# The first step's bias summed in four PSUM banks, with six of its 32 units on GpSimd

## Chip, cores and metric

The kernel runs on one core of one Trainium2 chip. The metric is the device time of one execution in microseconds (us), the median of the runs shown. The engines are named as in the profile: PE is TensorE's matmul and PEld its weight load, DVE is VectorE, ACT is ScalarE, POOL is GpSimd, SP is SyncE, which here only starts DMAs.

## The reference, cut to what matters

Four batches of 128 query rows attend, over four layers, to 2048 context rows each. One layer of the cross attention is

```
q = x Wq / sqrt(64) ; k = src Wk ; v = src Wv          (16 heads of 64)
hbias   = relu(dist[..., None] @ Wth + bth)            (32 units per element)
qs_bias = (hbias @ Wto + bto)[..., 0]                  (one 128 x 2048 bias for all heads)
w   = softmax(k.q + mask + qs_bias)
out = (w @ v) Wo
```

and a feed-forward block follows. `dist` is the same 128 x 2048 array per batch in every layer; the scalars Wth, bth, Wto and bto are the layer's own. Then come a causal self attention and a mixture of eight experts, which the change doesn't touch.

## The kernel before

One step is one (layer, batch) pair, 16 in all, layer by layer. A step takes its 16 heads one after the other in slots: PE makes the scores, DVE adds the bias and finds the maximum, ACT takes the exponential, POOL splits the result into two fp16 parts, DMA transposes them, and PE multiplies them with the context. Beside that, each step makes the bias of the step after it: ACT makes 64 half-wide units, DVE (and PE, for some) sums them in PSUM.

The first step's bias has no step before it, so the preparation (`prologue`) makes it, and that is where most of the change lies. The preparation does three things at once:

- It merges the weights. For each layer Wq with Wk, and Wv with Wo, become two 128 x 128 matrices per head. The layers are taken last first. Merged weights of a layer go to `w_score` and `w_value`, and from there to DRAM; layer 0 comes last, so its weights also stay where the first step reads them.
- It transposes the context (`ctx_n` to `ctx_t`, two fp16 parts), and POOL splits the untransposed context into two parts (`ctx_h`), which SP stores in DRAM.
- It sums the first bias: for unit k of 32, ACT makes `first_unit` = relu(side * Wth[k] + bth[k]), 128 x 2048, double-buffered, and DVE adds Wto[k] times it to `bias_sum` in SBUF. The mask is added after unit 4.

PE's share is a written list, `fills`, of 77 groups of products, each one PSUM bank wide: per layer six groups of weight transposes (`turn_w`), four of context transposes (`turn_c`) and eight of merges, then the transposed biases and rows (`turn_b`, `turn_x`) and three groups of first queries. Group n goes into bank n % 8, so PE waits until group n - 8 was emptied. ACT and DVE empty the groups between units of the bias: `due(n, k)` lets group n be emptied after unit k when 27 n < 77 (k - 3), some 2.9 groups a unit. A context or query group is emptied twice: ACT writes its upper part, then DVE subtracts that and writes the lower part. Of the other groups DVE empties those with n % 5 == 1 and ACT the rest. Each engine walks its own list in order, so a group that isn't ready holds back the units behind it.

SP's queue in the preparation is one list too: loads of `raw` weights and context, stores of merged weights (`store`, each waiting until its groups are emptied) and of context parts, in the order of the code. The preparation is a block of its own; all engines wait at its end for each other before the first step starts.

Of the kernel before, what the change touches and what calls it, by code (L numbers as in the profile page):

```python
# [8 lines left out]
ALU = mybir.AluOpType  # L9
# [4 lines left out]
T = 2048  # L14
# [95 lines left out]
def cross_attention(nc, a, top, mem, sem, sbuf, psum, g_):  # L110
# [100 lines left out]
    @block.sync  # L211
    def _(sp):
        def turn(kind, s, j, lower):

            if not lower and (kind != FIRST or j >= 4):
                sp.wait_ge(mixing, at(s, NH, j // 2 * 2 - 2))
            sp.wait_ge(lower_part if lower else upper_part, at(s, NH, j + 1))
            sp.dma_start_transpose(probs_t[:, (j // 2) % 2, lower, :, j % 2, :], part[:, j % 2, lower, :]).then_inc(
                (lower_turned if lower else upper_turned)[j % 2], 16)

        def body(kind, s, par):
            if kind != FIRST and (s - 1) % B == 0:

                lay = (s - 1) // B
                sp.wait_ge(small, small_count(kind, s, -1))
                sp.dma_start(wf1[:, :], a["L0_xattn_Wf1"][lay]).then_inc(ffn_in, 16)
                sp.dma_start(wf2[:, :, :], a["L0_xattn_Wf2"][lay].rearrange("(c p) d -> p c d", p=128)).then_inc(ffn_in, 16)
                sp.dma_start(bf2[:, :], a["L0_xattn_bf2"][lay:lay + 1, :]).then_inc(ffn_in, 16)
            if kind == MID and (s + 1) % B == 0:

                sp.wait_ge(small, small_count(kind, s, 0))
                sp.dma_start(w_score[:, :, :], score_dram[(s + 1) // B]).then_inc(w_score_in, 16)
            if s + 2 < STEPS:

                if kind != FIRST:
                    sp.wait_ge(unit_ready, at(s, UNITS, 0))
                sp.dma_start(side[:, par * T:(par + 1) * T], side_dram[(s + 2) % B]).then_inc(side_next, 16)
            for j in range(NH):
                turn(kind, s, j, 0)
                if j == 8 and s + 2 < STEPS:  # L240

                    sp.wait_ge(bias_added, at(s, UNITS, K + 1))
                    b2 = (s + 2) % B
                    sp.dma_start(mask[:, :], mask_dram[b2:b2 + 1, :].to_broadcast([128, T])).then_inc(mask_loaded, 16)
                if j == 3 and kind != FIRST and s % B == 0:

                    sp.wait_ge(small, small_count(kind, s, 3))
                    sp.dma_start(w_value[:, :, :], value_dram[s // B]).then_inc(w_value_in, 16)
                if j == 5 and kind != LAST:

                    if kind != FIRST:
                        sp.wait_ge(mixing, at(s, NH, 0))
                    sp.dma_start(ctx_h[:, 1 - par, :, :, :], parts_dram[(s + 1) % B]).then_inc(ctx_next, 16)
                turn(kind, s, j, 1)

        steps(body)
# [414 lines left out]
def prologue(nc, a, mem, sem, sbuf, psum, v):  # L671
# [12 lines left out]
    with ExitStack() as tmp:  # L684
        raw = sbuf(tmp, "raw", [128, 2, 4 * NH * HD])
        ctx_n = sbuf(tmp, "ctx_n", [128, NB, 128])
        bias_sum = sbuf(tmp, "bias_sum", [128, T])
        first_unit = sbuf(tmp, "first_unit", [128, 2, T])
        w_t = sbuf(tmp, "w_t", [128, 3, NH // 2, 128])
        bf1_rows = sbuf(tmp, "bf1_rows", [L * FC, 128])  # L690
        ps = psum(tmp, "ps_pro", [128, 8, 512])

        first_unit_ready, first_added = sem("first_unit_ready"), sem("first_added")
        filled = sem("filled")
        emptied_a, emptied_v = sem("emptied_a"), sem("emptied_v")
        x_in, gw_in, bf1_in = sem("x_in"), sem("gw_in"), sem("bf1_in")
# [3 lines left out]
        merged_out = sem("score_weights_out"), sem("value_weights_out")  # L700
        consts, parts_out = v["consts"], v["parts_out"]
        rows, powed, gw_own = sem("rows"), sem("powed"), sem("gw_own")
        mask_used = sem("mask_used")
        upper_ctx, lower_ctx = sem("upper_ctx"), sem("lower_ctx")
        uppers = sem("uppers")

        fills = []  # L710
        for i in range(L):
# [16 lines left out]
        def _(sp):  # L728
# [22 lines left out]
            for i in range(L):  # L751
                lay = L - 1 - i
                if i >= 2:
                    store(i - 2)

                    sp.wait_ge(filled, where[("merge", i - 2, 1, 3)] + 1)
                for w in range(3):
                    sp.dma_start(raw[:, i % 2, w * 1024:(w + 1) * 1024], weights[w][lay]).then_inc(raw_in[i % 2], 16)
                sp.dma_start(raw[:, i % 2, 3072:4096].rearrange("p (c d) -> p c d", d=128), wo_dram[lay]).then_inc(raw_in[i % 2], 16)
                if i >= 1:  # L760
                    sp.wait_ge(filled, where[("turn_c", i - 1, 0, 3)] + 1)
                    sp.wait_ge(lower_ctx, i)
                    sp.dma_start(parts_dram[B - i], ctx_h[:, 0, :, :, :]).then_inc(parts_out, 16)
                sp.dma_start(ctx_n[:, :, :], v["ctx_dram"][B - 1 - i]).then_inc(ctx_in, 16)
                if i == 1:

                    sp.wait_ge(mask_used, 1)
                    sp.dma_start(mask[:, :], v["mask_dram"][1:2, :].to_broadcast([128, T])).then_inc(mask_loaded, 16)
                    sp.dma_start(side[:, T:2 * T], v["side_dram"][1]).then_inc(side_in[1], 16)
            for i in (2, 3):  # L770
                store(i)
            sp.wait_ge(lower_ctx, B)
            sp.dma_start(parts_dram[0], ctx_h[:, 0, :, :, :]).then_inc(parts_out, 16)
            sp.wait_ge(parts_out, 16 * B)
            sp.wait_ge(side_in[1], 16)
            for w in range(2):
                sp.wait_ge(merged_out[w], 16 * L)

        @block.gpsimd
        def _(pool):  # L780
# [15 lines left out]
            def split_ctx(i):  # L796
# [5 lines left out]
                pool.wait_ge(upper_ctx, i + 1)  # L802
                pool.tensor_tensor(ctx_h[:, 0, 1, :, :], ctx_n[:, :, :], ctx_h[:, 0, 0, :, :], ALU.subtract).then_inc(lower_ctx, 1)

            pool.wait_ge(rows, 1)
            pool.tensor_tensor(rdev[:, :], dev[:, :], half[:, 1:2].to_broadcast([128, B]), ALU.pow).then_inc(powed, 1)
            add_bto(0)
            split_ctx(0)
            pool.wait_ge(rows, 2)
            pool.tensor_tensor(dev[:, 0:1], moments[:, 0, 1:2], half[:, 0:1], ALU.pow).then_inc(powed, 1)  # L810
            split_ctx(1)
            add_bto(1)
            for i in range(2, B):
                split_ctx(i)

        @block.tensor
        def _(pe):
            pe.wait_ge(consts, 6)
            for n, (what, i, w, c) in enumerate(fills):
                if n >= 8:  # L820
                    emptied(pe, n - 8)
                bank = ps[:, n % 8, :]
                if what == "turn_w":
                    if (w, c) == (0, 0):
                        pe.wait_ge(raw_in[i % 2], 64 * (i // 2 + 1))
# [39 lines left out]
        def empty(eng, n, vector):  # L865

            what, i, w, c = fills[n]
            bank = ps[:, n % 8, :]
            eng.wait_ge(filled, n + 1)
            scale = 1.0  # L870
            if what == "turn_w":
# [43 lines left out]
        def _(act):  # L915
# [1 line left out]
            act.wait_ge(side_in[0], 16)  # L917
            nf = 0
            for k in range(K):
                if k >= 2:  # L920

                    act.wait_ge(first_added, k - 1)
                act.activation(first_unit[:, k % 2, :], side[:, 0:T], ACT.Relu, scale=gw_all[:, k:k + 1],  # L923
                               bias=gw_all[:, K + k:K + k + 1]).then_inc(first_unit_ready, 1)
                while nf < len(mine[0]) and due(mine[0][nf], k):
                    empty(act, mine[0][nf], False)
                    nf += 1

        @block.vector
        def _(dve):  # L930
# [13 lines left out]
            dve.wait_ge(gw_in, 16 * (3 + L))  # L944

            wto = gw_all[:, :].rearrange("p (l n) -> p l n", l=L)[:, :, 2 * K:3 * K]
            own(dve.tensor_scalar(wto, wto, Q_UP, None, ALU.mult))
            nf = 0
            for k in range(K):
                dve.wait_ge(first_unit_ready, k + 1)  # L950
                if k == 0:
                    dve.tensor_scalar(bias_sum[:, :], first_unit[:, 0, :], gw_all[:, 2 * K:2 * K + 1], None, ALU.mult).then_inc(first_added, 1)
                else:
                    dve.wait_ge(first_added, k)
                    dve.scalar_tensor_tensor(out=bias[:, 0, :] if k == K - 1 else bias_sum[:, :], in0=first_unit[:, k % 2, :],  # L955
                                             scalar=gw_all[:, 2 * K + k:2 * K + k + 1], in1=bias_sum[:, :],
                                             op0=ALU.mult, op1=ALU.add).then_inc(first_added, 1)
                if k == 4:

                    dve.wait_ge(mask_ready, 1)  # L960
                    dve.wait_ge(first_added, k + 1)
                    dve.tensor_tensor(bias_sum[:, :], bias_sum[:, :], mask[:, :], ALU.add).then_inc(mask_used, 1)
                    dve.wait_ge(mask_used, 1)
                if k == 1:

                    dve.wait_ge(powed, 1)
# [12 lines left out]
                while nf < len(mine[1]) and due(mine[1][nf], k):  # L979
                    empty(dve, mine[1][nf], True)  # L980
                    nf += 1


def self_attention_and_experts(nc, a, out, top, mem, sem, sbuf, psum, v):
# [452 lines left out]
```

## Time and profile before

| what | value |
|---|---|
| median of 3 runs | 2358.31 us (2353.14 to 2364.09) |
| profiled execution: its own time | 2356.86 us |
| profiled execution: span from first to last instruction | 2355.1 us |
| mean granted TensorE clock | 0.944 of full |
| busy share of the span | PE 85%, DVE 86%, ACT 81%, POOL 73% |
| first instruction of the first step | 140.25 us |

The own time is that of the whole profiled execution, and the span lies within it. A busy share is an average over stages: the preparation is about 6% of the span, and what bounds it is read from rows of its own stretch. Where a matmul shows as busy, it may be waiting in the pipeline.

### The profile page before, as it was taken

What the parts mean: (1) busy time and instruction counts of PE and PEld (TensorE: products, weight loads), DVE (VectorE), ACT (ScalarE), POOL (GpSimd) and SP (SyncE); (2) the same over time, 40 slices, a digit from 0 to 9 for tenths busy, and PEclk for the clock granted to TensorE, in tenths of its full rate; (3) what the DMA queues carried; (4) which work ended last, traced back from release to release, by engine and by line L of the source; (5) the groups of instructions that cost most, each with busy time, mean ns of one, the idle gap of its engine ahead of it and who ended that gap; (6) DMA issues with size and microseconds to landing.
All of it is one profiled execution on the core that took longest, in us unless ns stands there. A gap on an engine that the chain in (4) does not pass through costs nothing. (4 is left out here: it accounts for less than half of the span.)

```text
span 2355.1 us, 34587 instructions
## 1 busy us (share of the span) xinstructions
PE 2006.6 (85%) x12337; PEld 1338.8 (57%) x12337; DVE 2029.1 (86%) x3335; ACT 1910.3 (81%) x2201; POOL 1723.4 (73%) x725
## 2 busy tenths in 40 slices
PE   3768988898988888898889898889889888988779
PEld 3735555555655555565555555555555555655666
DVE  6989999999999999999999999999999999952442
ACT  5878989898989898898989898989889898833153
POOL 3337879787878888787978787888878797898100
PEclk8679999999999999999999999999999999998789
DMA  6648888878888888888888887888788877787300
GB/s 221 233 124 165 161 155 159 154 153 179 155 163 173 159 170 154 166 165 164 157 170 153 171 153 147 171 168 169 153 181 154 174 136 152 135 154 142 81 1 6
DMA packets 1100895, 359.04 MB, mean 152 GB/s; under 512 B 1075310, under 2 KB 1087284, under 8 KB 1092404
## 3 DMA queue, kind: packets, MB, share of 16 engines
q1 hardware_dynamic: 1096316, 356.61, 75.2%
q8 instruction: 99, 1.62, 0.3%
q10 hardware_dynamic: 4408, 0.22, 0.1%
q14 instruction: 72, 0.59, 0.1%
HBM read 75.47 MB, written 12.85 MB: 38 GB/s over the span
## 5 line engine op out<-in xcount | busy, mean ns | idle before, releaser
L469 ACT ACTIVATE unit<-side,gw_all 128x1024 f32<-128x1024 f32 x960 | 1139.2, 1234 | 11.3 <-DVE ps_g L568 2.9
L269 POOL TENSOR_TENSOR part<-probs,part 128x2048 f16<-128x2048 f32 x256 | 1046.5, 4088 | 20.5
L568 DVE SCALAR_TENSOR_TENSOR ps_g<-unit,gw_all,ps_g 128x1024 f32<-128x1024 f32 x780 | 1002.1, 1285 | 67.8 <-PE ps_g L386 18.2
L372 PE MATMUL ps_u<-probs_t,ctx_h 128*128 128x256 f16 x6144 | 778.0, 279 | 23.0 <-DMA probs_t<-part 23.0
L372 PEld LDWEIGHTS ps_u<-probs_t,ctx_h 128*128 128x128 f16 x6144 | 614.3, 100 | 220.0 <-issue 114.1
L265 POOL CAST part<-probs 128x2048 f16<-128x2048 f32 x256 | 483.9, 1890 | 331.0 <-ACT probs L499 330.9
L499 ACT ACTIVATE probs<-probs,negmax 128x2048 f32<-128x2048 f32 x256 | 512.4, 2002 | 259.2 <-DVE negmax L618 259.1
L347 PE MATMUL ps_s<-ctx_t,q_t 128*128 128x512 f16 x3072 | 706.2, 380 | 2.9 <-DVE tops L615 2.9
L615 DVE CUSTOM_DVE_ANT_0 probs<-ps_s,bias 128x1024 f32<-128x1024 f32 x512 | 608.5, 1220 | 16.0 <-PE ps_s L347 9.6
L347 PEld LDWEIGHTS ps_s<-ctx_t,q_t 128*128 128x128 f16 x3072 | 301.1, 98 | 314.4 <-DVE tops L615 3.9
L386 PE MATMUL ps_g<-unit,diag 128*128 128x512 f32 x480 | 272.3, 696 | 227.0 <-DVE ps_g L568 219.3
L386 PEld LDWEIGHTS ps_g<-unit,diag 128*128 128x128 f32 x480 | 88.4, 204 | 348.4 <-issue 228.6
L955 DVE SCALAR_TENSOR_TENSOR bias_sum<-first_unit,gw_all,bias_sum 128x2048 f32<-128x2048 f32 x30 | 89.8, 2995 | 3.6 <-ACT first_unit L923 2.7
L397 PE MATMUL ps_m<-w_value,mix_t 128*128 128x128 f32 x512 | 79.6, 279 | 0.6 <-ACT mix_t L524 0.6
L283 POOL TENSOR_TENSOR y_acc<-y_acc,y_part 128x256 f32<-128x256 f32 x80 | 79.1, 989 | 0.0
L923 ACT ACTIVATE first_unit<-side,gw_all 128x2048 f32<-128x2048 f32 x32 | 67.0, 2100 | 14.7 <-DVE bias_sum L955 14.7
L613 DVE MEMSET pace<- 128x1 f32 x512 | 30.2, 59 | 52.5 <-PE ps_s L347 43.5
L397 PEld LDWEIGHTS ps_m<-w_value,mix_t 128*128 128x128 f32 x512 | 69.0, 196 | 2.7 <-issue 0.8
L568 DVE SCALAR_TENSOR_TENSOR ps_g<-unit,gw_all,mask 128x1024 f32<-128x1024 f32 x30 | 70.4, 2345 | 0.2 <-issue 0.2
L408 PE MATMUL ps_m<-x_t,w_score 128*128 128x128 f32 x488 | 64.5, 275 | 0.0
L1080 POOL TENSOR_TENSOR rdev<-dev,half 128x4 f32<-128x4 f32 x3 | 3.1, 1018 | 82.8 <-DVE dev L1361 77.7
L618 DVE TENSOR_SCALAR negmax<-tops 128x1 f32<-128x1 f32 x256 | 54.7, 214 | 9.1
(196 smaller groups left out, 1319.7 us busy)
## 6 DMA issues: line engine op xcount, KB each, us to landing
side<-in_fside_BxSxS SPq DMA_DIRECT2D x16, 1024.0 KB, 6.8
mask<-in_mask_Bx1x1xS_ff SPq DMA_DIRECT2D x16, 1024.0 KB, 6.3
ctx_h<-ctx_parts SPq DMA_DIRECT2D x15, 1024.0 KB, 6.2
probs_t<-part SPq DMA_TRANSPOSE x512, 4.3
ctx_parts<-ctx_h SPq DMA_DIRECT2D x4, 1024.0 KB, 6.5
score_weights<-w_score SPq DMA_DIRECT2D x4, 1024.0 KB, 4.3
value_weights<-w_value SPq DMA_DIRECT2D x4, 1024.0 KB, 4.8
w<-in_L_ffn_w SPq DMA_DIRECT2D x16, 256.0 KB
```

What stands on the lines that cost most here:

```text
L265: pool.tensor_copy(part[:, j % 2, 0, :], probs[:, j % 2, :]).then_inc(upper_part, 1)
L269: pool.tensor_tensor(part[:, j % 2, 1, :], probs[:, j % 2, :], part[:, j % 2, 0, :], ALU.subtract).then_inc(lower_part, 1)
L283: pool.tensor_tensor(y_acc[:, :, :], y_acc[:, :, :], y_part[:, p % 2, :, :], ALU.add).then_inc(y_added, 1)
L347: mm = pe.matmul(ps_s[:, lo:lo + 512], q_t[:, q_part, j, :], ctx_t[:, c_part, bcol + lo:bcol + lo + 512], start=(q_part, c_part) == (0, 0) ...
L372: mm = pe.matmul(ps_u[:, 0:256], ctx_h[:, own, c_part, k, :], probs_t[:, par, p_part, k, :, :].rearrange("p h f -> p (h f)"), start=k == 0 ...
L386: mm = pe.matmul(ps_g[:, lo:lo + 512], diag[:, BY_TENSOR.index(k), :], unit[:, m % 4, lo:lo + 512], start=False, stop=True, skip_group_che ...
L397: mm = pe.matmul(ps_m[:, i * 128:(i + 1) * 128], mix_t[:, i * 128:(i + 1) * 128], w_value[:, (head + i) % NH, :], start=True, stop=True)
L469: act.activation(unit[:, m % 4, :], side[:, lo:lo + T // 2], ACT.Relu, scale=gw(to, k), bias=gw(to, K + k)).then_inc(unit_ready, 1)
L499: act.activation(probs[:, j % 2, :], probs[:, j % 2, :], ACT.Exp, scale=-1.0, bias=negmax[:, j % 2:j % 2 + 1], accum_out=sums[:, j:j + 1]) ...
L568: dve.scalar_tensor_tensor(out=bias[:, 1 - par, lo:hi] if k == K - 1 else ps_g[:, :], in0=unit[:, m % 4, :], scalar=gw(s + 1, 2 * K + k), ...
L615: dve.tensor_tensor_reduce(probs[:, j % 2, lo:hi], ps_s[:, lo:hi], bias[:, par, lo:hi], -1.0 / Q_UP, HIGH, ALU.add, ALU.min, tops[:, h:h + ...
L955: dve.scalar_tensor_tensor(out=bias[:, 0, :] if k == K - 1 else bias_sum[:, :], in0=first_unit[:, k % 2, :], scalar=gw_all[:, 2 * K + k:2 ...
```

## The change

The change has four parts.

- Bank layout. `ps_pro`, which PE fills in the preparation, shrinks from eight PSUM banks to four; group n goes into bank n % 4 and waits for group n - 4. The other four banks hold `ps_bias`, 128 x 2048.
- The sum. DVE sums 26 of the 32 units in `ps_bias` in place of `bias_sum`. The units 2, 7, 12, 16, 20 and 24 go to POOL: ACT writes them to a single buffer, `pool_unit`, POOL multiplies it by Wto[k] in place and adds it to `bias[:, 0, :]`, the first of them to the mask. DVE adds the two sums at the end, and no longer adds the mask.
- Stores. The merged weights of layer 0 are no longer stored to DRAM, and SP waits for three stores of each kind in place of four.
- Order. SP's wait for all stores of context parts moves from the end of the preparation to slot 5 of the first step, in front of the load that reads them. SP loads the second mask after POOL's first unit in place of DVE's mask addition. POOL's list takes the six units in between the four `split_ctx`, and the second mask's preparation (`add_bto(1)`) goes to its end.

The diff, without declarations and comments:

```
@@ cross_attention, sync, slot 5 of a step
                     if kind != FIRST:
                         sp.wait_ge(mixing, at(s, NH, 0))
+                    else:
+                        sp.wait_ge(parts_out, 16 * B)
                     sp.dma_start(ctx_h[:, 1 - par, :, :, :], parts_dram[(s + 1) % B]).then_inc(ctx_next, 16)
@@ prologue
-        bias_sum = sbuf(tmp, "bias_sum", [128, T])
+        pool_unit = sbuf(tmp, "pool_unit", [128, T])
...
-        ps = psum(tmp, "ps_pro", [128, 8, 512])
+        ps = psum(tmp, "ps_pro", [128, 4, 512])
+        ps_bias = psum(tmp, "ps_bias", [128, T])
...
+        BY_POOL = (2, 7, 12, 16, 20, 24)
+        BY_VECTOR = tuple(k for k in range(K) if k not in BY_POOL)
@@ sync
-                    sp.wait_ge(mask_used, 1)
+                    sp.wait_ge(pool_unit_step, 2)
                     sp.dma_start(mask[:, :], v["mask_dram"][1:2, :].to_broadcast([128, T])).then_inc(mask_loaded, 16)
...
-            for i in (2, 3):
-                store(i)
+            store(2)
             sp.wait_ge(lower_ctx, B)
             sp.dma_start(parts_dram[0], ctx_h[:, 0, :, :, :]).then_inc(parts_out, 16)
-            sp.wait_ge(parts_out, 16 * B)
             sp.wait_ge(side_in[1], 16)
             for w in range(2):
-                sp.wait_ge(merged_out[w], 16 * L)
+                sp.wait_ge(merged_out[w], 16 * (L - 1))
@@ gpsimd
+            def add_first(n):
+                k = BY_POOL[n]
+                pool.wait_ge(pool_unit_ready, n + 1)
+                pool.tensor_scalar(pool_unit[:, :], pool_unit[:, :], gw_all[:, 2 * K + k:2 * K + k + 1], None,
+                                   ALU.mult).then_inc(pool_unit_step, 1)
+                pool.wait_ge(pool_unit_step, 2 * n + 1)
+                if n == 0:
+                    pool.wait_ge(mask_ready, 1)
+                pool.tensor_tensor(bias[:, 0, :], (bias[:, 0, :] if n else mask[:, :]), pool_unit[:, :], ALU.add).then_inc(
+                    pool_unit_step, 1)
...
             add_bto(0)
+            pool.wait_ge(wto_scaled, 1)
+            add_first(0)
             split_ctx(0)
             pool.wait_ge(rows, 2)
             pool.tensor_tensor(dev[:, 0:1], moments[:, 0, 1:2], half[:, 0:1], ALU.pow).then_inc(powed, 1)
+            add_first(1)
             split_ctx(1)
+            add_first(2)
+            add_first(3)
+            split_ctx(2)
+            add_first(4)
+            add_first(5)
+            split_ctx(3)
             add_bto(1)
-            for i in range(2, B):
-                split_ctx(i)
@@ tensor
-                if n >= 8:
-                    emptied(pe, n - 8)
-                bank = ps[:, n % 8, :]
+                if n >= 4:
+                    emptied(pe, n - 4)
+                bank = ps[:, n % 4, :]
@@ scalar
             for k in range(K):
-                if k >= 2:
-                    act.wait_ge(first_added, k - 1)
-                act.activation(first_unit[:, k % 2, :], side[:, 0:T], ACT.Relu, ...).then_inc(first_unit_ready, 1)
+                if k in BY_POOL:
+                    n = BY_POOL.index(k)
+                    if n:
+                        act.wait_ge(pool_unit_step, 2 * n)
+                    dst, ready = pool_unit[:, :], pool_unit_ready
+                else:
+                    n = BY_VECTOR.index(k)
+                    if n >= 2:
+                        act.wait_ge(first_added, n - 1)
+                    dst, ready = first_unit[:, n % 2, :], first_unit_ready
+                act.activation(dst, side[:, 0:T], ACT.Relu, ...).then_inc(ready, 1)
@@ vector
-                if k == 4:
-                    dve.wait_ge(mask_ready, 1)
-                    dve.wait_ge(first_added, k + 1)
-                    dve.tensor_tensor(bias_sum[:, :], bias_sum[:, :], mask[:, :], ALU.add).then_inc(mask_used, 1)
...
+                if k in BY_VECTOR:
...
+                    if n == 0:
+                        dve.tensor_scalar(ps_bias[:, :], first_unit[:, 0, :], g, None, ALU.mult).then_inc(first_added, 1)
+                    else:
+                        dve.wait_ge(first_added, n)
+                        dve.scalar_tensor_tensor(out=ps_bias[:, :], in0=first_unit[:, n % 2, :], scalar=g, in1=ps_bias[:, :],
+                                                 op0=ALU.mult, op1=ALU.add).then_inc(first_added, 1)
...
+            dve.wait_ge(first_added, len(BY_VECTOR))
+            dve.wait_ge(pool_unit_step, 2 * len(BY_POOL))
+            dve.tensor_tensor(bias[:, 0, :], ps_bias[:, :], bias[:, 0, :], ALU.add).then_inc(first_added, 1)
```

## Rows read from the trace of the kernel before

**Rows 1.** Stretch of the preparation: us, busy us of each engine (instructions), PEclk, DMA share, GB/s

```profile
17.00:140.00 123.00, 78.32 (x442) 74.52 (x442) 117.58 (x83) 97.48 (x98) 44.21 (x12) 0.69 0.63 225
```

**Rows 2.** Instructions by line, 0 to 140 us: count, busy us, mean ns, idle before

```profile
L955 DVE SCALAR_TENSOR_TENSOR bias_sum<-first_unit,gw_all,bias_sum 128x2048 f32<-128x2048 f32 x30 | 89.8, 2995 | 3.6 <-ACT first_unit L923 2.7
L923 ACT ACTIVATE first_unit<-side,gw_all 128x2048 f32<-128x2048 f32 x32 | 67.0, 2100 | 14.7 <-DVE bias_sum L955 14.7
...
L905 ACT ACTIVATE w_t<-ps_pro 128x512 f32<-128x512 f32 x19 | 10.3, 584 | 1.0 <-PE ps_pro L828 1.0
...
L899 DVE TENSOR_TENSOR ctx_t<-ps_pro,ctx_t 128x512 f16<-128x512 f32 x16 | 10.2, 682 | 0.0
...
L861 PE MATMUL ps_pro<-x_t,w_score 128*128 128x128 f32 x24 | 5.5, 426 | 3.0 <-DVE w_value L903 3.0
...
L955 DVE SCALAR_TENSOR_TENSOR bias<-first_unit,gw_all,bias_sum 128x2048 f32<-128x2048 f32 x1 | 2.3, 2345 | 0.0
L962 DVE TENSOR_TENSOR bias_sum<-bias_sum,mask 128x2048 f32<-128x2048 f32 x1 | 2.3, 2291 | 0.1
...
L968 DVE TENSOR_SCALAR x_all<-x_all,moments,rdev 128x128 f32<-128x128 f32 x4 | 1.4, 343 | 0.1
L952 DVE TENSOR_SCALAR bias_sum<-first_unit,gw_all 128x2048 f32<-128x2048 f32 x1 | 1.3, 1285 | 0.2 <-ACT first_unit L923 0.2
```

**Rows 3.** Waits, 0 to 130 us: total, times, longest

```profile
ACT first_unit L923 <- DVE bias_sum L955: 14.7, 10, 3.0
```

**Rows 4.** Timeline, start and end of the preparation: start us, us, what

```profile
17.80 6.06 ACT L923 ACTIVATE first_unit<-side,gw_all 128x2048 f32<-128x2048 f32 x3
...
20.00 1.28 DVE L952 TENSOR_SCALAR bias_sum<-first_unit,gw_all 128x2048 f32<-128x2048 f32 x1 [0.25 <-ACT first_unit L923]
...
129.48 0.32 SPq L734 DMA_DIRECT2D value_weights<-w_value  x1
...
137.62 2.35 DVE L955 SCALAR_TENSOR_TENSOR bias<-first_unit,gw_all,bias_sum 128x2048 f32<-128x2048 f32 x1
140.25 0.33 SPq L237 DMA_DIRECT2D side<-in_fside_BxSxS  x1
```

**Rows 5.** Timeline, a DVE sum beside a POOL subtraction, and one alone

```profile
54.07 6.01 POOL L803 TENSOR_TENSOR ctx_h<-ctx_n,ctx_h 128x2048 f16<-128x2048 f32 x1
...
56.23 5.99 DVE L955 SCALAR_TENSOR_TENSOR bias_sum<-first_unit,gw_all,bias_sum 128x2048 f32<-128x2048 f32 x1
...
69.19 2.34 DVE L955 SCALAR_TENSOR_TENSOR bias_sum<-first_unit,gw_all,bias_sum 128x2048 f32<-128x2048 f32 x1
```

**Rows 6.** Line L568 over the whole span: shortest, median, longest ns

```profile
L568 DVE SCALAR_TENSOR_TENSOR ps_g<-unit,gw_all,ps_g x780: 1266/1287/1292, 150.0 to 2053.1; 128x1024 f32<-128x1024 f32 x195
L568 DVE SCALAR_TENSOR_TENSOR ps_g<-unit,gw_all,mask x30: 1284/2679/2847, 148.6 to 1997.9; 128x1024 f32<-128x1024 f32 x30
```

**Rows 7.** POOL's instructions by line, whole span

```profile
L269 POOL TENSOR_TENSOR part<-probs,part 128x2048 f16<-128x2048 f32 x256 | 1046.5, 4088 | 20.5
...
L314 POOL TENSOR_SCALAR mask<-mask,gw_all 128x2048 f32<-128x2048 f32 x14 | 27.8, 1989 | 0.0
```

**Rows 8.** Timeline of PE in the preparation: first merges of three layers, one layer's weight transposes

```profile
43.65 5.87 PE L848 MATMUL ps_pro<-w_t 64*128 64x128 f32 x29
...
94.50 5.84 PE L848 MATMUL ps_pro<-w_t 64*128 64x128 f32 x29 [7.55 <-DVE w_t L903]
...
106.36 5.06 PE L828 MATMUL ps_pro<-ident,raw 128*128 128x128 f32 x24
...
114.61 3.47 PE L848 MATMUL ps_pro<-w_t 64*128 64x128 f32 x32 [1.45 <-ACT w_t L905]
```

**Rows 9.** Stretches of one us within merges and transposes, columns as in rows 1

```profile
70.00:71.00 1.00, 1.00 (x7) 1.00 (x7) 1.00 (x1) 1.00 (x1) 0.00 (x0) 0.50 1.12 393
...
112.00:113.00 1.00, 1.00 (x11) 0.92 (x9) 1.00 (x1) 1.00 (x1) 0.00 (x0) 1.00 0.00 0
...
116.00:117.00 1.00, 1.00 (x14) 1.00 (x13) 0.90 (x2) 1.00 (x3) 0.00 (x0) 1.00 0.00 0
```

More of the change, by code:

```diff
@@ L690, in prologue @@
         bf1_rows = sbuf(tmp, "bf1_rows", [L * FC, 128])
-        ps = psum(tmp, "ps_pro", [128, 8, 512])
+        ps = psum(tmp, "ps_pro", [128, 4, 512])
+        ps_bias = psum(tmp, "ps_bias", [128, T])
         first_unit_ready, first_added = sem("first_unit_ready"), sem("first_added")
+        pool_unit_ready, pool_unit_step = sem("pool_unit_ready"), sem("pool_unit_step")
+        wto_scaled = sem("wto_scaled")
         filled = sem("filled")
@@ L702, in prologue @@
         rows, powed, gw_own = sem("rows"), sem("powed"), sem("gw_own")
-        mask_used = sem("mask_used")
         upper_ctx, lower_ctx = sem("upper_ctx"), sem("lower_ctx")
         uppers = sem("uppers")
+        BY_POOL = (2, 7, 12, 16, 20, 24)
+        BY_VECTOR = tuple(k for k in range(K) if k not in BY_POOL)
         fills = []
@@ L867, in empty @@
             what, i, w, c = fills[n]
-            bank = ps[:, n % 8, :]
+            bank = ps[:, n % 4, :]
             eng.wait_ge(filled, n + 1)
@@ L919, in _ @@
             for k in range(K):
-                if k >= 2:
-                    act.wait_ge(first_added, k - 1)
-                act.activation(first_unit[:, k % 2, :], side[:, 0:T], ACT.Relu, scale=gw_all[:, k:k + 1],
-                               bias=gw_all[:, K + k:K + k + 1]).then_inc(first_unit_ready, 1)
+                if k in BY_POOL:
[8 more added lines that the diff above has]
+                    dst, ready = first_unit[:, n % 2, :], first_unit_ready
+                act.activation(dst, side[:, 0:T], ACT.Relu, scale=gw_all[:, k:k + 1],
+                               bias=gw_all[:, K + k:K + k + 1]).then_inc(ready, 1)
                 while nf < len(mine[0]) and due(mine[0][nf], k):
@@ L946, in _ @@
             wto = gw_all[:, :].rearrange("p (l n) -> p l n", l=L)[:, :, 2 * K:3 * K]
-            own(dve.tensor_scalar(wto, wto, Q_UP, None, ALU.mult))
+            dve.tensor_scalar(wto, wto, Q_UP, None, ALU.mult).then_inc(wto_scaled, 1)
+            dve.wait_ge(wto_scaled, 1)
             nf = 0
             for k in range(K):
[L950 to L957, printed above, removed]
-                if k == 4:
-                    dve.wait_ge(mask_ready, 1)
-                    dve.wait_ge(first_added, k + 1)
-                    dve.tensor_tensor(bias_sum[:, :], bias_sum[:, :], mask[:, :], ALU.add).then_inc(mask_used, 1)
-                    dve.wait_ge(mask_used, 1)
+                if k in BY_VECTOR:
+                    n = BY_VECTOR.index(k)
+                    g = gw_all[:, 2 * K + k:2 * K + k + 1]
+                    dve.wait_ge(first_unit_ready, n + 1)
+                    if n == 0:
[4 more added lines that the diff above has]
+                                                 op0=ALU.mult, op1=ALU.add).then_inc(first_added, 1)
                 if k == 1:
```

## The prediction

> **What bounds the kernel now.** Only the preparation changes its work, so I read its stretch first, then the lines within it, who waits there, and last PE's part, since the change takes half of PE's banks. In the stretch of 123 us, DVE is busy 117.58, ACT 97.48, PE 78.32 and POOL 44.21 [rows 1]. DVE has no room: its sum waits for ACT just 2.7 us [rows 2], while ACT waits 14.7 us for the sum [rows 3]. The sum's last piece starts at 137.62, lasts 2.35, and the first step begins at 140.25 [rows 4]. So the sum on DVE sets the preparation's end, and nothing later depends on which engine made the first bias. One microsecond there is one of 2356.86 (own time) or 2358.31 (median): the sum is made against the former, and the median is 1.45 higher, within the runs' spread.
>
> The sum is dear because of POOL. Alone a piece takes 2.34 us; beside POOL's subtraction of 6.01 it took 5.99 [rows 5], which makes the mean 2995 ns [rows 2]. The main loop has the same operation half as wide, and there the form that reads and writes PSUM takes 1266 to 1292 ns through all of POOL's work, the form with the mask in SBUF up to 2847 [rows 6]. So the price goes with the second SBUF operand.
>
> **DVE, part by part.** Removed: 89.8 and 2.3 for 31 pieces, 1.3 for the first product, 2.3 for the mask [rows 2], together 95.7. Added: 26 pieces in PSUM and one closing addition. A 2048-wide piece in PSUM isn't in the trace. The 512-wide eviction takes 0.68 [rows 2], the 1024-wide sum 1.29 [rows 6]; going on along that line gives 2.50. Bounds are the SBUF form's 2.34 [rows 5] and twice 1.29, 2.57. I take 2.50 for all 27: 67.5. The first product, with one tensor as source, takes 1.28 in SBUF now [rows 2]; no row shows it written to PSUM, so its bounds are 1.28 and 2.50, and I take 2.50, as PSUM is where it is nearest to the other pieces. The Trainium skill, "VectorE: DVE Perf Modes", section "Why PSUM operands drop a tier", speaks against the move here: a PSUM operand takes from an fp32 operation the mode that handles two elements at a time. By that rule the first product costs the 2.50 that is in the sum; by the row of now the sum would be 1.2 less. So DVE goes from 117.6 to 89.4 busy, 28 less, and stops being the bound even at 2.57.
>
> **ACT.** The units stay 32, also those for POOL, and the evictions don't change. A unit takes 2.0 (three in 6.06 [rows 4]), an eviction 0.58, some 0.5 when they follow each other. ACT starts at 17.80 with 97 us to do: 114.8 if nothing holds it. Behind its last unit DVE needs 2.5 for that and 2.5 for the closing addition, where before only 2.35 stood: 119.8. Against the 139.97 at which DVE ends now the gain can't be over 20.
>
> **POOL.** Per unit one scaling, 1.99 in the main loop, and one addition, at 4.09 if as fast as the subtraction there [rows 7], at 6.01 if DVE holds it back as before [rows 5]. I take 6.1 per unit, since DVE's sums now have one SBUF operand. Six are 37 us; with 44 that it has, 81, spread over a preparation of 120 or more. Even at 8 a unit its last, unit 24, the last context split and the second mask take some 16 us from the moment ACT has made unit 24, and ACT and DVE need seven more units, over 22 us, for theirs. So DVE's new wait for POOL at the end costs nothing. ACT's wait for the single buffer costs nothing either while four units (some 13 us) are longer than one of POOL's (6 to 8). If POOL were late, units 16 to 24 on ACT would be, and the evictions behind them.
>
> **Edits that cost nothing.** The two stores not made: the last was issued at 129.48 [rows 4] and lay beside 10 us of DVE's sum; with a shorter preparation it would have begun to show, so leaving it out only keeps cover. SP's wait moved to slot 5 of the first step stands before one load and behind it the transposes of that slot; the stores it waits for are issued in the preparation, several slots earlier. SP's wait for POOL's first unit, in place of the mask addition: behind it are two loads and the first weight store, none needed for several units. The later second mask is needed only by the first step's first unit, after the block's end.
>
> **The four banks.** Here part of the gain goes. With eight banks PE ran up to eight groups ahead; now a group waits until the fourth before it is emptied, which ACT or DVE does only between units, in list order. For the start, PE's first merge needs the first context group emptied by DVE after unit 6: from 20.00 [rows 4] six pieces (15.0), the rows' normalisation (1.4 and some small ones, 2.7 [rows 2]), two evictions (1.3) and 1.5 of waiting: 40.5, against 43.65 [rows 8]: 3 us won.
>
> From there to the first merge of the last layer, 43.65 to 114.61, three layers take 71.0 now [rows 8]. What a layer takes afterwards hangs on PE's clock. At the granted 0.50 (1.2 GHz), four merge groups took about 6 us, at 1.00 (2.4 GHz) 3.47 [rows 8, 9], so 1.5 or 0.87 per group. A layer at 1.2 GHz: eight merges 12.0, six weight groups 4.9 [rows 8], four context groups 2, and the holds that I find by going through the list: a context group's bank comes free only behind a sum (2.5 + 0.6), of which 2 us are exposed after two merges; a weight group that DVE empties holds the last context groups 3.5 more. Together 24.4, three times 73.2: 2 us lost. At 2.4 GHz PE is no longer the limit; ACT is, with 6.3 units of 2.0 and 16 evictions of 0.5, 20.6, three times 61.8: 9 us won.
>
> The tail, from the last layer's first merge to the end, is 25.4 now [rows 4, 8]. After: six units (12), twelve evictions (6), two more for the first queries, at 1.8 a group [rows 2], and the 5 of DVE behind the last unit: 25, at either clock 2 less or more.
>
> The clock follows no row that I can carry over. The same merges ran at 0.50 in one layer and at 1.00 in the next, and it was 1.00 late in the transposes before [rows 9]. PE's work stays and its stretch shrinks, which speaks for more at 1.00; its short pauses for banks speak against it. I take half and half: cycles of 21.9, 65.7 for three, 5 won. With 3 at the start and nothing in the tail, 8; a hand-over between engines costs 0.3 in the timeline's gaps where one waits for the other, and some ten of those holds are new, 3 lost. **Sum: 5 us won, 2352 for this execution, 2353 for the median.**
>
> **Rivals.** *ACT sets the pace.* If most merges run at 2.4 GHz, and holds hide behind ACT, it is 3 + 9 + 2 = 14: 2344. For it: ACT is the busiest engine after DVE's 28 us are gone; against it: with eight banks only the last layer's first merges ran at 1.00 among the rows shown [rows 8, 9].
>
> *PE stays at 1.2 GHz.* Then 3 - 2 - 2 - 3 = 4 lost, 2362. For it: PE pauses for banks several times a layer, and two of three rows of first merges are already slow ones (5.84 and 5.87 [rows 8]); against it: the stretches at 1.00 [rows 9]. The Trainium skill, "TensorE: Matmul & The Clock Gate", section "A second HAM failure mode: psum-queue depth-cycling", says that cycling through PSUM banks makes PE idle briefly between groups, so that its clock goes back and forth and is paid for between bursts; by that rule this rival would gain. That the clock goes back and forth with eight banks already agrees with the trace (0.50 and 1.00 [rows 9]).
>
> *Slower: DVE becomes the gate of the banks.* It empties four context groups and one or two others a layer, each behind a piece of 2.5: 3.4 with eviction and hand-over. I count about two exposed per layer. The outcome passes 0.5% (11.8 us) on the slow side from five more on, over four layers; with three more per layer it loses 41 - 5 = 36: 2394. For it: with eight banks PE already waited 7.55 for a DVE eviction before one layer's merges [rows 8]. Against it: DVE has 28 us less to do, and in the six steps of POOL's units it empties at once.
>
> *The change doesn't do what it says:* the PSUM sums stay tied to POOL, at 3.0 each. Then DVE's 95.7 become 82, DVE stays level with ACT, and with the four banks' holds the time is as before, 2358. The 780 pieces within 26 ns of each other [rows 6] are against it.
>
> **How the numbers follow.** My forecast, 5 won (0 to 10): 0.44. ACT's pace: 0.25. PE at 1.2 GHz: 0.19. DVE as gate: 0.08. Tied to POOL: 0.04. A change of 0.5% is about what can be told from none. Faster by more is ACT's pace and the forecast's edge: 0.28. Slower is the DVE gate less its mild end: 0.07. Within: 0.65. The range, 2341 to 2364, goes from ACT's pace with all hand-overs hidden (17 won) to PE at 1.2 GHz with pieces at 2.57 (6 lost), and leaves out the gate.
>
> **What would show it.** In the changed kernel's profile the pieces on `ps_bias` should last 2.3 to 2.6 whatever POOL does, POOL's subtractions 4.1 instead of 6.0 and its additions about 4, DVE some 90 busy in the preparation. The first merge should start near 40 and the first step near 135; PE should wait for DVE's evictions of context groups, and ACT's waits for the sum be gone, replaced by waits for PE's groups. Wrong it would be if the first step began before 128 (the clock up, or the due times absorbing the holds) or after 146 (more holds), or if the steps after it took another time than now.

## The result: 13 us slower

The changed kernel takes 2372.06 us (median of 14 runs, 2363.74 to 2377.70), the kernel before on the same chip 2359.28. The ratio is 1.0056, interval 1.0044 to 1.0068: slower by 0.56%, outside the predicted range.

The profiled execution has an own time of 2371.95, a span of 2369.9 and a mean granted clock of 0.938. Its timeline shows where the preparation's milestones lie now (start us, us, what, and in brackets the idle time before it and what ended it):

```profile
53.37 5.54 PE L872 MATMUL ps_pro<-w_t 64*128 64x128 f32 x29 [2.89 <-DVE ctx_t L923]
...
126.06 5.87 PE L872 MATMUL ps_pro<-w_t 64*128 64x128 f32 x29 [3.95 <-DVE ctx_t L923]
...
148.69 2.35 DVE L990 SCALAR_TENSOR_TENSOR ps_bias<-first_unit,gw_all,ps_bias 128x2048 f32<-128x2048 f32 x1
...
151.06 2.29 DVE L1012 TENSOR_TENSOR bias<-ps_bias,bias 128x2048 f32<-128x2048 f32 x1
153.64 0.33 SPq L237 DMA_DIRECT2D side<-in_fside_BxSxS  x1
```

The first step starts at 153.64 in place of 140.25 [rows 4], 13.4 later: all of the loss. What follows it takes 2369.9 - 153.64 = 2216.3, before 2355.1 - 140.25 = 2214.9. The 13.4 divide at the first merge of the first layer and of the last one [rows 8]:

| stretch | before | after | difference |
|---|---|---|---|
| until the first merge | 43.65 | 53.37 | +9.7 |
| three layers | 70.96 | 72.69 | +1.7 |
| last layer and tail, to the first step | 25.64 | 27.58 | +1.9 |

So most of it is lost before the first merge. The lines of the preparation (count, then busy us, mean ns, and idle time before) point to the place:

```profile
L990 DVE SCALAR_TENSOR_TENSOR ps_bias<-first_unit,gw_all,ps_bias 128x2048 f32<-128x2048 f32 x25 | 58.8, 2353 | 26.4 <-ACT first_unit L954 26.2
L954 ACT ACTIVATE first_unit<-side,gw_all 128x2048 f32<-128x2048 f32 x26 | 54.2, 2092 | 13.9 <-DVE ps_bias L990 13.9
L814 POOL TENSOR_SCALAR pool_unit<-pool_unit,gw_all 128x2048 f32<-128x2048 f32 x6 | 32.7, 5446 | 27.9 <-ACT pool_unit L954 27.9
...
L819 POOL TENSOR_TENSOR bias<-bias,pool_unit 128x2048 f32<-128x2048 f32 x5 | 22.7, 4532 | 0.4
L808 POOL TENSOR_TENSOR ctx_h<-ctx_n,ctx_h 128x2048 f16<-128x2048 f32 x4 | 16.3, 4076 | 0.3
L996 DVE TENSOR_SCALAR x_all<-x_all,moments,rdev 128x128 f32<-128x128 f32 x4 | 15.3, 3818 | 0.1
...
L987 DVE TENSOR_SCALAR ps_bias<-first_unit,gw_all 128x2048 f32<-128x2048 f32 x1 | 2.4, 2354 | 0.3 <-ACT first_unit L954 0.3
```

The sum did what it was to do: 25 pieces at 2353 ns, where 30 took 2995 [rows 2]. But the four normalisations of the rows (L996), 128x128 each, went from 343 ns [rows 2] to 3818. They stand in DVE's list behind its second piece, and everything behind them waits. The timeline of that moment:

```profile
23.96 5.45 POOL L814 TENSOR_SCALAR pool_unit<-pool_unit,gw_all 128x2048 f32<-128x2048 f32 x1 [1.28 <-ACT pool_unit L954]
24.67 15.38 DVE L996 TENSOR_SCALAR x_all<-x_all,moments,rdev 128x128 f32<-128x128 f32 x4
...
29.50 4.50 POOL L819 TENSOR_TENSOR bias<-mask,pool_unit 128x2048 f32<-128x2048 f32 x1
33.94 1.89 POOL L806 CAST ctx_h<-ctx_n 128x2048 f16<-128x2048 f32 x1
35.91 4.06 POOL L808 TENSOR_TENSOR ctx_h<-ctx_n,ctx_h 128x2048 f16<-128x2048 f32 x1
...
42.88 2.10 ACT L954 ACTIVATE first_unit<-side,gw_all 128x2048 f32<-128x2048 f32 x1 [13.88 <-DVE ps_bias L990]
...
45.95 1.12 PE L852 MATMUL ps_pro<-ident,raw 128*128 128x128 f32 x4 [15.91 <-DVE w_t L927]
```

Four POOL instructions follow each other: the two of its first unit and the two of its first context split. DVE's four small ones span 24.67 to 40.05, and POOL's four end at 29.41, 34.00, 35.83 and 39.97. Taken one by one, the normalisations end at 29.50, 34.08, 35.91 and 40.05, each 0.08 or 0.09 after a POOL instruction. They last 4.83, 4.55, 1.80 and 4.10 instead of 0.34: DVE gets one in only between two of POOL's. Meanwhile ACT waits 13.88 for a buffer of the sum and PE 15.91 for a bank that DVE should empty.

### The profile page after: what moved, and what is told of

It is laid out like the page before. It is cut to its first block and busy times, and to the rows that moved or that the text cites. A ratio compares the mean times of both kernels' runs of the same rounds, so it can differ in the third digit from the quotient of the medians.

```text
span 2369.9 us, 34582 instructions
## 1 busy us (share of the span) xinstructions
PE 2017.1 (85%) x12337; PEld 1345.7 (57%) x12337; DVE 2014.7 (85%) x3329; ACT 1911.8 (81%) x2201; POOL 1770.5 (75%) x737
## 5 line engine op out<-in xcount | busy, mean ns | idle before, releaser
L471 ACT ACTIVATE unit<-side,gw_all 128x1024 f32<-128x1024 f32 x960 | 1140.8, 1235 | 14.7 <-PEq L686 5.0
L990 DVE SCALAR_TENSOR_TENSOR ps_bias<-first_unit,gw_all,ps_bias 128x2048 f32<-128x2048 f32 x25 | 58.8, 2353 | 26.4 <-ACT first_unit L954 26.2
L954 ACT ACTIVATE first_unit<-side,gw_all 128x2048 f32<-128x2048 f32 x26 | 54.2, 2092 | 13.9 <-DVE ps_bias L990 13.9
```

What stands on the lines that cost most here:

```text
L471: act.activation(unit[:, m % 4, :], side[:, lo:lo + T // 2], ACT.Relu, scale=gw(to, k), bias=gw(to, K + k)).then_inc(unit_ready, 1)
```

## The experiments

The first step's start, read from one profiled execution, is sharper here than the time. Two profiles each of two kernels below put it at 135.72 and 135.20, and at 132.20 and 132.16, while the steps behind it took between 2210 and 2224 us over all the kernels. The ratio's interval doesn't cover what differs from one chip to another: the same kernel gave 0.9929 on one (*e3*) and 0.9984 on another (*e10*). On the chip of *e1* to *e4* the medians lie, beside that of the kernel before, 6 to 13 us lower than the first step's shift says; for the changed kernel and *e5* to *e11* the two agree within 3 us. Why isn't known. So single ratios are read to half a per cent, and the smaller questions by the first step.

**e1: the rows ahead of POOL's first unit.** In the changed kernel POOL takes its part of the second norm before its unit, not behind the context split, so that its wide work begins after DVE's normalisations.

```
             pool.wait_ge(wto_scaled, 1)
+            pool.wait_ge(rows, 2)
+            pool.tensor_tensor(dev[:, 0:1], moments[:, 0, 1:2], half[:, 0:1], ALU.pow).then_inc(powed, 1)
             add_first(0)
             split_ctx(0)
-            pool.wait_ge(rows, 2)
-            pool.tensor_tensor(dev[:, 0:1], moments[:, 0, 1:2], half[:, 0:1], ALU.pow).then_inc(powed, 1)
```

> The changed kernel with one move in POOL's list: the wait for the rows and the root behind it stand before POOL's first unit, so POOL runs no wide instruction while DVE normalises the rows. Theory 'blocked rows' (DVE's four small normalisations, 15.38 us in the changed kernel against 1.48 before, each wait behind a whole instruction of POOL): they last about 1.5 us together again, the first merge starts near 40 instead of 53.4, the first step near 140 instead of 153.6, and the time is that of the kernel before, ratio 0.998 to 1.002. Rival 'four banks' (the loss sits in the holds for banks, the blocked rows are hidden behind them): the stall goes, but the first step still starts at 150 or later, ratio 1.004 or more.

Measured: 0.998 (0.9965 to 0.9995), 2358.62 beside 2364.24 for the kernel before. Timeline:

```profile
24.93 1.49 DVE L996 TENSOR_SCALAR x_all<-x_all,moments,rdev 128x128 f32<-128x128 f32 x4
...
40.31 5.86 PE L872 MATMUL ps_pro<-w_t 64*128 64x128 f32 x29 [3.46 <-DVE ctx_t L923]
...
113.32 5.79 PE L872 MATMUL ps_pro<-w_t 64*128 64x128 f32 x29 [3.94 <-DVE ctx_t L923]
...
140.82 0.33 SPq L237 DMA_DIRECT2D side<-in_fside_BxSxS  x1
```

The stall is gone (15.38 to 1.49) and the first step starts 12.8 earlier than in the changed kernel, 0.6 later than before the change. The order of POOL's list alone made the change a loss.

**e2: four banks alone.** The kernel before, with four transpose banks and nothing else.

```
-        ps = psum(tmp, "ps_pro", [128, 8, 512])
+        ps = psum(tmp, "ps_pro", [128, 4, 512])
...
-                if n >= 8:
-                    emptied(pe, n - 8)
-                bank = ps[:, n % 8, :]
+                if n >= 4:
+                    emptied(pe, n - 4)
+                bank = ps[:, n % 4, :]
```

> The kernel before with four of its eight banks for the products and nothing else changed; DVE still sums all 32 units in SBUF. 'Blocked rows': four banks cost little where DVE is the bound, 0 to 6 us, first step at 140 to 146, ratio 1.000 to 1.003. 'Four banks': they cost most of the 13 us, first step at 150 or later, ratio 1.004 to 1.007.

Measured: 1.0036 (1.0019 to 1.0053). Timeline:

```profile
42.65 1.11 PE L828 MATMUL ps_pro<-ident,raw 128*128 128x128 f32 x4 [9.37 <-DVE w_t L903]
...
152.02 0.33 SPq L237 DMA_DIRECT2D side<-in_fside_BxSxS  x1
```

PE stands 9.37 us for a group that DVE empties only behind its fifth piece and the mask; the first step starts 11.8 later than with eight banks. With DVE's old load the banks cost 11.8. A first step at 150 or later is the outcome that 'Four banks' named, so 'Blocked rows' was wrong to expect that four banks cost little where DVE is the bound, though right on the stall (*e1*). Beside *e1*, where banks and relief together come to 0.6, this says what became of DVE's relief: it pays for the banks and leaves nothing, and the stall is the loss on top.

**e5: a shorter POOL instruction in the stall.** The changed kernel, with the scaling written as two operations, the second times 1.0; the mask line of that form takes 1.97 on a tile of the same size.

```
-... gw_all[:, 2 * K + k:2 * K + k + 1], None, ALU.mult).then_inc(pool_unit_step, 1)
+... gw_all[:, 2 * K + k:2 * K + k + 1], 1.0, ALU.mult, ALU.mult).then_inc(pool_unit_step, 1)
```

> The changed kernel, with POOL's scaling of a unit written as two operations (times Wto[k], times 1.0) in place of one; the order is that of the changed kernel. The scaling took 5.45 us a unit, the two-operation mask line on a tile of the same size 1.97. Theory 'rows are blocked': each of the four normalisations ends with a POOL instruction, so their stall is made of the POOL instructions that lie there. If the scaling falls from 5.45 to about 2.0, the stall falls by the same 3.5 us, from 15.4 to about 11.9, and the first step starts 3 to 4 us earlier, near 150. Rival 'the stall has another cause' (DVE's own work on PSUM, a DMA): 15.4 stays, and the first step stays near 153.6. If the scaling itself stays at 5.4, it isn't the form of the instruction that makes it slow, and nothing moves.

Measured: 1.004 (1.0019 to 1.0062). Lines and timeline:

```profile
L814 POOL TENSOR_SCALAR pool_unit<-pool_unit,gw_all 128x2048 f32<-128x2048 f32 x6 | 11.9, 1979 | 41.9 <-ACT pool_unit L954 41.9
```

```profile
23.99 1.98 POOL L814 TENSOR_SCALAR pool_unit<-pool_unit,gw_all 128x2048 f32<-128x2048 f32 x1 [1.26 <-ACT pool_unit L954]
24.70 11.95 DVE L996 TENSOR_SCALAR x_all<-x_all,moments,rdev 128x128 f32<-128x128 f32 x4
...
150.39 0.33 SPq L237 DMA_DIRECT2D side<-in_fside_BxSxS  x1
```

The scaling fell by 3.47, the stall by 3.43, the first step's start by 3.25. The stall is made of POOL's instructions, us for us.

**e4: half of the merges.** *e1* in which PE makes half of the products of each merge group.

```
                     rows_ = slice(64 * odd, 64 * odd + 64)
-                    for k in range(4):
+                    for k in range(2):
```

> The kernel with the rows first, and each merge group makes two of its four products (half of the merged weights is left out; what is stored there is stale), so PE has about 27 us less to do in the preparation and everything else keeps its order and count. If PE's merges at 1.2 GHz take up the gain, the first step starts 10 us or more earlier than with the rows first alone, near 128. If the banks' holds on DVE and ACT take it up, it starts no more than 4 us earlier.

Measured: 0.9934 (0.9911 to 0.9957), first step at 131.11, 9.7 earlier than *e1*: just short of the 10 expected if the merges take up the gain, and far from the 4 of the rival. PE's merges are on the path, but with half of them gone the preparation is still not at the floor of 119.8 that the prediction worked out for ACT.

**e3: DVE empties first.** *e1*, in which DVE empties the groups that are due before it adds its piece.

```
             for k in range(K):
+                while nf < len(mine[1]) and due(mine[1][nf], k):
+                    empty(dve, mine[1][nf], True)
+                    nf += 1
                 if k in BY_VECTOR:
...
-                while nf < len(mine[1]) and due(mine[1][nf], k):
-                    empty(dve, mine[1][nf], True)
-                    nf += 1
```

> The kernel with the rows first, and DVE empties the groups due after a unit before it adds that unit's piece, not behind it. If the holds for banks that DVE frees behind a 2.35 us piece are what takes up the 28 us that DVE saved, PE gets banks about 2.4 us earlier three times a layer, and the first step starts 4 to 12 us earlier than with the rows first alone. If PE's merges at 1.2 GHz take up the gain, it starts within 3 us of it.

Measured: 0.9929 (0.9907 to 0.9951); once more as *e10*, on another chip:

> The kernel with the rows first and DVE emptying first, once more, so that it stands beside the next on the same chip: 0.992 to 0.996.

0.9984 (0.9974 to 0.9995). The first step starts 5.1 and 5.6 earlier than in *e1*, so PE's wait for banks behind a piece was worth at least 5. One normalisation, `x_n`, is blocked even here, by POOL's context split; in *e1* it took 0.92, so the new order loses some 3 of its gain again:

```profile
39.55 4.06 POOL L808 TENSOR_TENSOR ctx_h<-ctx_n,ctx_h 128x2048 f16<-128x2048 f32 x1
39.71 3.98 DVE L1008 TENSOR_SCALAR x_n<-x_all,moments,rdev 128x128 f32<-128x128 f32 x1
```

**e7: the same order with eight banks.** The kernel before, with that loop moved in front of the sum.

> The kernel before, eight banks and the sum in SBUF, with one edit: DVE empties the groups that are due before a sum, not behind it. Theory 'the order pays only where banks are scarce': DVE's 117.6 us of work still set the end, so the ratio is 0.998 to 1.002 and the first step starts near 140. Rival 'the order is a gain of its own': the first step starts near 135, ratio near 0.997, and the gain of the best version would not be the bank change's.

Measured: 1.001 (0.9995 to 1.0025), first step at 143.48. The time is the expected one; the first step is 3.2 later, not near 140. Here too the new order puts `x_n` beside a POOL subtraction:

```profile
47.43 5.99 POOL L803 TENSOR_TENSOR ctx_h<-ctx_n,ctx_h 128x2048 f16<-128x2048 f32 x1
...
49.41 0.14 DVE L978 TENSOR_SCALAR dev<-dev 128x1 f32<-128x1 f32 x1
49.59 0.17 DVE L979 RECIPROCAL rdev<-dev 128x1 f32<-128x1 f32 x1
49.79 3.71 DVE L980 TENSOR_SCALAR x_n<-x_all,moments,rdev 128x128 f32<-128x128 f32 x1
```

In the kernel before it took 0.35. Those 3.4 us on DVE, the busiest engine, are about what the first step is late by, so without them the order would leave it near 140 (an estimate; no run took them out). In either case the order gains nothing where eight banks cover DVE's delay.

**e6: e3 with the two-operation scaling.**

> The kernel with the rows ahead of POOL's first unit and DVE emptying its groups before its sum, plus the two-operation scaling. POOL then needs some 21 us less for its six units. Theory 'POOL's late units hold ACT' would gain several us more (ratio near 0.990). Theory 'POOL is not on the path now': the same as without it, 0.992 to 0.994, with the first step near 136.

Measured: 0.9957 (0.9942 to 0.9972); once more as *e11*:

> The same with POOL's two-operation scaling, once more. Its first step started 3.5 us earlier in the profile, since x_n's normalisation no longer waits 4.0 behind POOL, but its ratio was not lower. If the 3.5 us are real, it is 3 to 4 us faster than the kernel beside it; if the steps behind it take them back, it is the same.

0.9957 (0.9942 to 0.9972), 2349.34 beside 2355.06 of *e10* on the same chip. The first step starts at 132.20 and 132.16, 3.0 to 3.6 earlier. Of POOL's 21 us no more came through, and 3.4 of it is one instruction that was blocked for a shorter time:

```profile
L1008 DVE TENSOR_SCALAR x_n<-x_all,moments,rdev 128x128 f32<-128x128 f32 x1 | 0.6, 560 | 0.0
```

So POOL's units are not on the path; what POOL blocks on DVE is. Both theories of *e6* missed: there are no several us from POOL's lateness as such (already in *e3* ACT's longest wait for POOL was 1.5), and the first step isn't near 136, since neither counted `x_n`.

**e8: the stores put back.** *e3* with `store(3)` and the wait for it.

> The kernel with the rows first and DVE emptying first, with the two stores of layer 0's merged weights put back and waited for at the preparation's end. Theory 'the stores lie under the last work': same time as without them, ratio 0.991 to 0.995, first step near 136. Rival 'the stores would show now that the preparation is shorter': the last merges of layer 0 are emptied late, the stores of 0.5 MB each are waited for, the first step starts 2 to 5 us later, ratio 0.994 to 0.996.

Measured: 0.9965 (0.995 to 0.998), first step at 135.73 beside 135.72 and 135.20. The ratio lies above the ranges of both theories, but *e10*, the kernel without the stores on the same chip, is at 0.9984, and the first step doesn't move: the stores, which are 1 MB each and not 0.5, cost nothing.

**e9: more evictions on DVE.** *e6* with two of five of the other groups emptied by DVE.

```
-        by_vector = [split[i] or i % 5 == 1 for i in range(len(fills))]
+        by_vector = [split[i] or i % 5 in (1, 3) for i in range(len(fills))]
```

> The kernel with rows first, DVE emptying first and the two-operation scaling, in which DVE empties two of five of the other groups in place of one of five. It moves some nine evictions, 5 us, from ACT to DVE. In the 114 us of its preparation ACT is busy 97 and DVE 85. Theory 'ACT sets the pace now': 3 to 5 us gained on the same kernel without this edit, which stands in this call too. Rival 'the banks' hand-overs set the pace': no gain, or 2 to 5 us lost, since an eviction by DVE waits behind a piece of 2.35 and PE's banks come free later.

Measured: 0.9948 (0.9933 to 0.9964), 2346.11 (2342.36 to 2351.83) beside 2349.34 (2345.47 to 2353.34) of *e11*; first step at 128.54, 3.6 earlier. The stretch 17 to 131 of *e11*, and then of *e9* (PE, PEld, DVE, ACT, POOL, clock, DMA share, GB/s):

```profile
17.00:131.00 114.00, 81.40 (x442) 76.49 (x442) 85.54 (x77) 97.22 (x98) 68.29 (x24) 0.68 0.63 224
```

```profile
17.00:131.00 114.00, 77.40 (x445) 70.64 (x446) 93.11 (x89) 93.92 (x89) 68.25 (x24) 0.74 0.64 227
```

The gain is the one that 'ACT sets the pace now' expected, and against 'the banks' hand-overs'. But the two runs' times overlap, and the granted clock was higher in this execution too (0.74 beside 0.68); no run separates the two, so that levelling DVE and ACT pays is likely, not shown. Of all versions this has the earliest first step: 11.7 us before that of the kernel before, where the change alone lost 13.4.

## Why the prediction was wrong

**The step that failed** is in "The four banks": the start of 40.5, with "the rows' normalisation (1.4 and some small ones, 2.7)". The 1.4 was read from a moment when POOL was idle, and POOL's list put a unit and a context split there. The four took 15.38, so the first merge came at 53.37. With the rows ahead of POOL (*e1*) it came at 40.31: the rest of that sum holds to 0.2, partly by luck, since its six pieces took 0.8 less than the 15.0 in it and its small instructions 0.5 more than the 2.7. The prediction gave a chance of 0.04 to DVE's being tied to POOL, and looked only at the wide sums; it didn't ask which small DVE instruction still had both ends in SBUF beside POOL. The Trainium skill, "SBUF — State Buffer", section "Who interferes with whom", says that a copy, cast or `tensor_scalar` in the mode that uses both port pairs, and an instruction of GpSimd, shut each other out for a whole instruction, by order of issue. Here the trace agrees (0.34 becomes 1.80 to 4.83, each ending 0.08 or 0.09 after one of POOL's), and by that rule the stall could have been priced beforehand: the four POOL instructions of that place.

**The clock.** The forecast took three layers as 65.7, half at 1.2 and half at 2.4 GHz. In the changed kernel the first merges of all four layers ran at the granted 0.50, but for the first moments of the first layer's (0.53 over 5.8 us). First and last layer:

```profile
54.00:55.00 1.00, 1.00 (x7) 1.00 (x6) 1.00 (x2) 0.00 (x0) 1.00 (x1) 0.50 0.84 236
...
127.00:128.00 1.00, 1.00 (x7) 1.00 (x6) 1.00 (x2) 0.00 (x0) 1.00 (x1) 0.50 0.00 0
```

The layers took 72.7 (*e1* 73.0), where the rival "PE stays at 1.2 GHz" said 73.2. Behind the start that rival was the right one. Of its sum, 3 - 2 - 2 - 3, *e1* has the start (3.3 won), the layers (2.1 lost) and the tail (1.9 lost); the 3 for hand-overs weren't lost beside them. The last layer's merges don't show what the banks do to the clock: with eight banks they ran at 1.00 in the kernel before (3.47 us [rows 8]) and at 0.50 in *e7* (5.83 us). So without the stall the change moves the first step by +0.6 (*e1*), where the forecast had 5 won and that rival 4 lost. Whether a higher clock would have given the 61.8 for three layers that the prediction names at 2.4 GHz stays open: no run could set it. The recorded clock isn't sure in every row either: over the first merges of *e1* it reads 1.00, but they take 5.86 us, as at 0.50. Two executions of one kernel that differed in it (0.69 and 0.72 over 17 to 131 in *e3* and, in its repeat, *e10*: below) differ by 0.5 in the first step.

```profile
17.00:131.00 114.00, 80.80 (x442) 75.68 (x442) 85.44 (x76) 97.41 (x98) 89.01 (x24) 0.69 0.63 224
```

```profile
17.00:131.00 114.00, 78.49 (x442) 72.80 (x442) 85.95 (x76) 97.02 (x98) 89.06 (x24) 0.72 0.63 224
```

**What held.** The pieces: 2.353 against 2.50, inside the bounds, and the same beside POOL's work and alone (2336 to 2356 ns, below). The first product in PSUM: 2.35, the price of the rule that the prediction weighed, not the 1.28 of the row. POOL's subtraction: 4.08 against 4.1. DVE without the stall: 85.6 busy in *e1*'s stretch 17 to 139, against 89.4; the difference is the 27 pieces at 0.15 less. The stores and the steps behind the preparation: nothing (*e8*, 2216.3 beside 2214.9). POOL's unit was mis-sized, 9.98 against 6.1 (scaling 5.45, addition 4.53), and as predicted POOL's lateness as such costs nothing (*e6*).

```profile
L990 DVE SCALAR_TENSOR_TENSOR ps_bias<-first_unit,gw_all,ps_bias x25: 2336/2354/2356, 22.4 to 148.7; 128x2048 f32<-128x2048 f32 x25
```

**The other rivals.** "ACT's pace" can have become true only in *e6*, behind three more edits, and *e9* fits it without showing it. "DVE becomes the gate of the banks" was right in its mechanism, not in its size: DVE's pieces in front of due groups cost 5 (*e1* to *e3*) to some 8 (where `x_n` isn't blocked, *e1* to *e6*), not 41. "Tied to POOL" fell for the sums and was true of the 128x128 normalisations, which it didn't name. The prediction's own sign for wrong, a first step after 146, came true by the stall, not by "more holds".

**Where DVE's 32 us went.** In *e1* DVE's busy time falls from 117.58 over 123 us [rows 1] to 85.58 over 122, 32.0 less where the prediction counted 28, and the first step doesn't start earlier. The stretch of *e1*, and its waits between 17 and 141 (total, times, longest), show the gap that opened:

```profile
17.00:139.00 122.00, 82.04 (x442) 76.57 (x442) 85.58 (x77) 98.10 (x98) 89.00 (x24) 0.78 0.59 210
```

```profile
DVE ps_bias L990 <- ACT first_unit L954: 26.1, 16, 4.0
...
PE ps_pro L872 <- DVE ctx_t L923: 10.6, 5, 3.9
ACT w_score L929 <- PE ps_pro L872: 9.1, 8, 2.1
...
ACT w_value L929 <- PE ps_pro L872: 5.8, 7, 1.4
```

DVE waits 26.1 for ACT (before 2.7 [rows 2]), and ACT, which waited 14.7 for the sum [rows 3], now waits 14.9 for PE's merges; PE waits 10.6 for DVE. So ACT, as busy as before, lost one wait and got another as long: with four banks each of the three engines holds another up. The totals don't say which wait counts; the runs do: shorter merges (9.7 by *e4*) and an earlier emptying (5 by *e3*) take a part of it back, and so perhaps does less on ACT (3.6 in *e9*, at a higher clock).

## What to carry over

When work is given to GpSimd, list every DVE instruction that will run beside it, the small ones too. Here a 128x128 `tensor_scalar` from SBUF to SBUF had to be priced at the GpSimd instruction that ran at that moment, not at its own length; a 128x1 `tensor_scalar` and a reciprocal at the same place had not (*e7*). A duration read beside an idle engine isn't a price beside a busy one. And relief of the busiest engine that is bought with buffers can be spent on the waits that those buffers covered, as it was here until the order of the work was changed with it.

## What the runs showed of the hardware

- POOL's `tensor_scalar` with one multiplication by a per-partition scalar took 5.45 us on 128x2048 fp32, and 1.98 with a second multiplication by 1.0 (*e5*, *e6*): the longer form is 2.75 times as fast.
- DVE's 128x128 `tensor_scalar` from SBUF to SBUF waited for whole POOL instructions (0.34 to 4.83), and for the rest of one that was running (`x_n`, 3.71 in *e7*). In the midst of the same POOL subtraction a 128x1 `tensor_scalar` took 0.14 and a 128x1 reciprocal 0.17: not every small instruction is held. DVE's wide sums with two SBUF sources were stretched along with POOL's (5.99 beside 6.01 [rows 5]) and those on PSUM not at all.
- In the stretch 122 to 123 of the changed kernel PE was 11% busy at a granted clock of 1.00, and the merges in the stretch 127 to 128 ran at 0.50.
